# One node stage of a four-layer graph network: groups of seven tiles become a software pipeline of two-tile units

### What does this kernel compute?

```python
h_local = elu((agg + x).reshape(n, 256) + gat_b)
h_local = _layer_norm(h_local, ln_local_g, ln_local_b)
h_attn = _layer_norm(x + y[inv], ln_global_g, ln_global_b)
gate = sigmoid(h_local @ wl.T + h_attn @ wg.T)
h = gate * h_local + (1.0 - gate) * h_attn
ff = relu(h @ ff1_w.T + ff1_b) @ ff2_w.T + ff2_b      # 512 hidden features
return _layer_norm(h + ff, ln2_g, ln2_b)
...
x = _layernorm(x + _L1_gnn_ref(x, ...))                # no gain, no shift
```

### What was edited?

The stage is written anew. A unit is two tiles (25 units, the last of one tile), the loops are unrolled, and most buffers exist twice, so each engine works in one iteration on units of different age (`now` is the newest, `four` the oldest). The sum for `h_local` and the sum `h + ff + ff2_b` are made by TensorE, by products with the identity and with a row of ones. Gain and shift of the two first norms are applied by ScalarE as it copies the transposes out of PSUM; gate and blend then run with the features on the partitions, so `h` isn't transposed for the feed-forward products. ScalarE and VectorE share the norms in another way: 1/sqrt(v) is exp(-0.5 ln v) on ScalarE, the offset is a small operation on GpSimd, and ScalarE scales the rows. The sigmoid is exp(-ln(1 + exp(-x))). The diff is shown without the removed lines (they are in the functions above), the declaration of semaphores and the loads of weights.

```diff
--- before.py
+++ after.py
@@ -1625,201 +1625,368 @@
                     link(dve.reciprocal(rden[:, :, :], z[:, :, :]))
+PAIR_TILES = [(lo, min(2, T - lo)) for lo in range(0, T, 2)]
+NU = len(PAIR_TILES)
+class Norm:
+    def __init__(self, st, name, eps):
+        self.eps = eps
+        self.s6, self.mv = st.sb(f"{name}_s6", [P, 2, 2, 6]), st.sb(f"{name}_mv", [P, 2, 2, 2])
+        self.log, self.rstd, self.less = (st.sb(f"{name}_{x}", [P, 2, 2]) for x in ("log", "rstd", "less"))
+        self.seen, self.logged, self.rooted, self.set = (st.sem(f"{name}_{x}") for x in ("seen", "logged", "rooted", "set"))
+    def stats(self, link, u, rows, n):
+        dve, b = link.eng, u % 2
+        for i in range(n):
+            link.n += 1
+            dve.bn_stats(self.s6[:, b, i, :], rows[:, i, :]).then_inc(link.sem, 1)
+        dve.wait_ge(link.sem, link.n)
+        for i in range(n):
+            dve.bn_aggr(self.mv[:, b, i, :], self.s6[:, b, i, :]).then_inc(self.seen, 1)
+    def root(self, act, u, n, free):
+        b = u % 2
+        act.wait_ge(self.seen, 2 * u + n)
+        if u >= 2:
+            act.wait_ge(free, u - 1)
+        act.activation(self.log[:, b, 0:n], self.mv[:, b, 0:n, 1], ACT.Ln, bias=self.eps[:, 0:1]).then_inc(self.logged, 1)
+        act.wait_ge(self.logged, u + 1)
+        act.activation(self.rstd[:, b, 0:n], self.log[:, b, 0:n], ACT.Exp, scale=-0.5).then_inc(self.rooted, 1)
+    def offset(self, pool, u, n, free):
+        b = u % 2
+        pool.wait_ge(self.rooted, u + 1)
+        if u >= 2:
+            pool.wait_ge(free, u - 1)
+        for i in range(n):
+            last = pool.tensor_scalar(self.less[:, b, i:i + 1], self.mv[:, b, i, 0:1], -1.0, self.rstd[:, b, i:i + 1], ALU.mult, ALU.mult)
+        last.then_inc(self.set, 1)
+    def scale(self, act, u, to, rows, n, done):
+        b = u % 2
+        act.wait_ge(self.set, u + 1)
+        for i in range(n):
+            last = act.activation(to[:, i, :], rows[:, i, :], ACT.Identity, scale=self.rstd[:, b, i:i + 1], bias=self.less[:, b, i:i + 1])
+        last.then_inc(done, 1)
 def layer1_nodes(nc, c, acc, xr, rden, rank_i, y_seq, w, table):
     with Stage(nc, "node1") as st:
...
         FF = 2 * D
         MF = FF // P
+        RING = 4
         wl, wg = st.sb("wl", [P, KD, D]), st.sb("wg", [P, KD, D])
         f1, f2, f1b = st.sb("f1", [P, KD, FF]), st.sb("f2", [P, MF, D]), st.sb("f1b", [P, MF])
...
+        cols = {n: st.sb(n, [P, KD]) for n in ("ln_local_g", "ln_local_b", "ln_global_g", "ln_global_b")}
+        wide = {n: st.sb(n, [P, D]) for n in ("ln2_g", "ln2_b")}
+        gat_b, ff2_b = st.sb("gat_b", [1, 2, D]), st.sb("ff2_b", [1, D])
+        yg = st.sb("yg", [P, RING, 2, D])
+        sc, e, r, z, hl, hg, s = (st.sb(x, [P, 2, 2, D]) for x in ("sc", "e", "r", "z", "hl", "hg", "s"))
+        lT, gT, gate, hT = (st.sb(x, [P, 2, KD, 2, P]) for x in ("lT", "gT", "gate", "hT"))
+        rT = st.sb("rT", [P, 2, MF, 2, P])
+        p_a, p_l, p_g = st.ps("p_a", [P, 2, D]), st.ps("p_l", [P, KD, 2, P]), st.ps("p_g", [P, KD, 2, P])
+        p_gate = st.ps("p_gate", [P, KD, 2, P])
+        p_f = [st.ps(f"p_f{i}", [P, 2, 2, P]) for i in range(2)]
+        p_s = [st.ps(f"p_s{i}", [P, 2, D]) for i in range(2)]
...
+        def units(i, *lags):
+            return [i - lag if 0 <= i - lag < NU else None for lag in lags]
         with nc.Block() as block:
             @block.sync
             def _(sp):
...
+                for u in range(0, NU, 4):
+                    end = min(u + 4, NU)
+                    at = slice(2 * u, min(2 * end, T))
+                    sp.wait_ge(out_set, end)
+                    sp.dma_start(tiles_of(table)[:, at, :], xr[:, at, :]).then_inc(kept, 16)
+                sp.wait_ge(kept, 16 * -(-NU // 4))
             @block.gpsimd
             def _(pool):
...
+                def gather(u):
+                    lo, n = PAIR_TILES[u]
+                    if u >= RING:
+                        pool.wait_ge(hg_set, u - RING + 1)
+                    for i in range(n):
+                        pool.indirect_dma_start(out=yg[:, u % RING, i, :], out_offset=None, in_=y_seq,
+                                                in_offset=bass.IndirectOffsetOnAxis(ap=rank_i[:, lo + i:lo + i + 1], axis=0)).then_inc(y_got[u % RING], 16)
+                for u in range(RING - 1):
+                    gather(u)
+                for i in range(NU + 3):
+                    now, one, three, later = units(i, 0, 1, 3, 1 - RING)
+                    if one is not None:
+                        local.offset(pool, one, PAIR_TILES[one][1], hl_set)
+                    if three is not None:
+                        second.offset(pool, three, PAIR_TILES[three][1], s_set)
+                    if now is not None:
+                        glob.offset(pool, now, PAIR_TILES[now][1], hg_set)
+                    if later is not None:
+                        gather(later)
             @block.scalar
             def _(act):
...
+                def parts(u):
+                    lo, n = PAIR_TILES[u]
+                    return u % 2, lo, n
+                def scale_global(u):
+                    b, _, n = parts(u)
+                    if u >= 2:
+                        act.wait_ge(g_turned, u - 1)
+                    glob.scale(act, u, hg[:, b, :, :], yg[:, u % RING, :, :], n, hg_set)
+                def scale_local(u):
+                    b, _, n = parts(u)
+                    if u >= 2:
+                        act.wait_ge(l_turned, u - 1)
+                    local.scale(act, u, hl[:, b, :, :], z[:, b, :, :], n, hl_set)
+                def move(u, turned, moved, to, p, gain, shift):
+                    b, _, n = parts(u)
+                    act.wait_ge(turned, u + 1)
+                    if u >= 2:
+                        act.wait_ge(h_set, u - 1)
+                    for k in range(KD):
+                        last = act.activation(to[:, b, k, 0:n, :], p[:, k, 0:n, :], ACT.Identity, scale=gain[:, k:k + 1], bias=shift[:, k:k + 1])
+                    last.then_inc(moved, 1)
+                def scale_second(u):
+                    b, _, n = parts(u)
+                    if u >= 2:
+                        act.wait_ge(out_set, u - 1)
+                    second.scale(act, u, s[:, b, :, :], p_s[b], n, s_set)
+                def elu(u):
+                    b, _, n = parts(u)
+                    act.wait_ge(a_made, u + 1)
+                    if u >= 2:
+                        act.wait_ge(local.seen, 2 * u - 2)
+                    act.activation(e[:, b, 0:n, :], p_a[:, 0:n, :], ACT.Exp).then_inc(e_set, 1)
+                    act.activation(r[:, b, 0:n, :], p_a[:, 0:n, :], ACT.Relu).then_inc(e_set, 1)
+                def gates(u):
+                    b, _, n = parts(u)
+                    act.wait_ge(gated, u + 1)
+                    if u >= 2:
+                        act.wait_ge(h_set, u - 1)
+                    x = gate[:, b, :, 0:n, :]
+                    act.activation(x, p_gate[:, :, 0:n, :], ACT.Exp, scale=-1.0).then_inc(gate_part, 1)
+                    act.wait_ge(gate_part, 2 * u + 1)
+                    act.activation(x, x, ACT.Ln, bias=c.ones[:, 0:1]).then_inc(gate_part, 1)
+                    act.wait_ge(gate_part, 2 * u + 2)
+                    act.activation(x, x, ACT.Exp, scale=-1.0).then_inc(gate_set, 1)
+                def feed(u):
+                    b, _, n = parts(u)
+                    if u >= 2:
+                        act.wait_ge(s_made, u - 1)
+                    for m in range(MF):
+                        act.wait_ge(f_made, u * 2 + m // 2 + 1)
+                        act.activation(rT[:, b, m, 0:n, :], p_f[m // 2][:, m % 2, 0:n, :], ACT.Relu, bias=f1b[:, m:m + 1]).then_inc(f_set, 1)
+                size = lambda u: PAIR_TILES[u][1]
+                act.wait_ge(weights, 16 * loads + 1)
+                for i in range(NU + 4):
+                    now, one, two, three, four = units(i, 0, 1, 2, 3, 4)
+                    if four is not None:
+                        last_norm.root(act, four, size(four), out_set)
+                    if one is not None:
+                        scale_global(one)
+                        local.root(act, one, size(one), hl_set)
+                        move(one, g_turned, g_moved, gT, p_g, cols["ln_global_g"], cols["ln_global_b"])
+                        scale_local(one)
+                    if three is not None:
+                        second.root(act, three, size(three), s_set)
+                    if now is not None:
+                        elu(now)
+                    if three is not None:
+                        scale_second(three)
+                    if one is not None:
+                        move(one, l_turned, l_moved, lT, p_l, cols["ln_local_g"], cols["ln_local_b"])
+                    if now is not None:
+                        glob.root(act, now, size(now), hg_set)
+                    if one is not None:
+                        gates(one)
```

(191 more changed lines are left out.)

22 lines of the change are left out of this document (removed).

### Where does the old version spend its time?

How to read it: one execution, slowest core, us unless ns; L and a number is a source line. 1 busy time by engine, 2 the same in 40 slices (tenths; PEclk the granted TensorE clock), 3 DMA queues, 4 the chain that set the end, 5 groups by cost and what they waited for, 6 DMA issues and landing times. The chain is left out here.

```text
span 8777.8 us, 111367 instructions
## 1 busy us (share of the span) xinstructions
PE 5217.7 (59%) x16913; PEld 3418.7 (39%) x16914; DVE 5857.5 (67%) x11845; ACT 3431.2 (39%) x10745; POOL 5893.3 (67%) x5946
## 2 busy tenths in 40 slices
PE   0033155656576776577775656666667777677775
PEld 0021044445232333344443444444445444445443
DVE  9989644445699999766666864444446666655556
ACT  0001033333444444588883210000048888533333
POOL 4777777776788888577772117777427777377775
PEclk9999977777777777777777878778877777777777
DMA  1021133333100000344551003333225555354444
GB/s 31 1 20 39 50 105 105 105 105 111 41 10 10 14 10 8 92 133 132 132 132 51 25 29 105 105 105 105 75 80 133 133 133 133 93 134 131 130 130 118
DMA packets 383968, 731.14 MB, mean 83 GB/s; under 512 B 137089, under 2 KB 205074, under 8 KB 383186
## 3 DMA queue, kind: packets, MB, share of 16 engines
q0 software_dynamic: 254432, 564.71, 24.1%
q1 hardware_dynamic: 129394, 164.96, 6.7%
HBM read 672.47 MB, written 56.81 MB: 83 GB/s over the span
## 5 line engine op out<-in xcount | busy, mean ns | idle before, releaser
L730 POOL DMA_INDIRECT pass_g<-tab,pass_stage x3328 | 3167.6, 952 | 1190.8 <-issue 1009.7
L751 PE MATMUL pass_agg<-pass_msg,pass_oh 128*128 128x260 f32 (+2 forms) x6656 | 2519.5, 545 | 725.9 <-ACT pass_msg L692 521.6
L813 DVE TENSOR_TENSOR acc<-acc,pass_agg 128x260 f32 (+2 forms) x4160 | 1762.8, 424 | 1528.5 <-PE pass_agg L751 1090.4
L751 PEld LDWEIGHTS pass_agg<-pass_msg,pass_oh 128*128 128x128 f32 x6656 | 1711.0, 273 | 1409.4 <-ACT pass_msg L692 483.7
L692 ACT ACTIVATE pass_msg<-pass_g,pass_msg 128x64 f32<-128x64 f32 (+1 forms) x7488 | 1954.0, 351 | 10.1
L161 POOL DMA_INDIRECT by_dst<-mamba_spay,mamba_sidx x782 | 1022.3, 1307 | 255.4 <-issue 228.0
L730 POOL DMA_INDIRECT pass_g<-table,pass_stage x832 | 786.6, 945 | 269.2 <-issue 253.1
L199 POOL DMA_INDIRECT by_src<-place_spay,place_sidx x782 | 750.5, 960 | 309.8 <-issue 237.8
L751 PE MATMUL pass_agg<-pass_g,pass_oh 128*128 128x258 f32 x1664 | 562.2, 510 | 402.0 <-DMA pass_g<-tab,pass_stage 381.8
L739 PE MATMUL pass_ed<-pass_edb,pass_ohT 128*128 x2520 | 340.8, 185 | 772.7 <-issue 679.0
L1274 PE MATMUL mamba_pY<-mamba_hC,ident 128*128 128x448 f32 x896 | 535.2, 733 | 352.4 <-DVE mamba_hC L1564 352.3
(11 more groups left out here) (322 smaller groups left out, 6283.5 us busy)
## 6 DMA issues: line engine op xcount, KB each, us to landing
pass_row<-local_rows SPq DMA_DIRECT2D x318, 256.0 KB, 3.6
pass_g<-tab,pass_stage POOLq DMA_INDIRECT x3328
pass_g<-table,pass_stage POOLq DMA_INDIRECT x832
tab<-acc SPq DMA_DIRECT2D x14, 910.0 KB, 4.3
by_src<-place_spay,place_sidx POOLq DMA_INDIRECT x782
by_dst<-mamba_spay,mamba_sidx POOLq DMA_INDIRECT x782
tab<-acc SPq DMA_DIRECT2D x7, 899.5 KB
place_x_in<-in_x_dram SPq DMA_DIRECT2D x7, 896.0 KB, 5.2
```

The costliest lines, as they stand in the source:

```text
L730: pool.indirect_dma_start(out=g[:, k, j, 0:gw], out_offset=None, in_=table, in_offset=bass.IndirectOffsetOnAxis(ap=stage[:, k, j:j + 1], a ...
L751: pe.matmul(p_agg[j % 4][:, 0:mw], oh[:, k, j, :], msg[:, k % MD, j, 0:mw], start=True, stop=True).then_inc(agg, 1)
L813: dve.tensor_tensor(acc[:, tid, 0:mw], acc[:, tid, 0:mw], p_agg[j % 4][:, 0:mw], ALU.add).then_inc(added, 1)
```

### What were the times without the change?

| | |
|---|---|
| time, median of 3 runs | 8774.0 us (8772.69 to 8775.37) |
| the profiled execution | 8779.48 us, its span 8777.8 us |
| busy over the span | PE 5217.7 us (59%), DVE 5857.5 (67%), ACT 3431.2 (39%), POOL 5893.3 (67%) |
| first VectorE instruction of the stage's work (L1773) | at 4681.0 us |
| start of L1773 in the seventh round | at 5102.3 us |
| last normalization of the stage (L939, `xr<-node_h`), start of the last | at 5229.8 us |
| ScalarE table loads from 4500 to 5150 us | 24, of 1283 ns each |

### What was predicted before the run?

ScalarE was taken to bound the new stage at 28 us a unit: 700 us for 25 units plus 20 us, 720 against 555 us; 8774 + 165 gives about 8940 us, with 8850 to 9030 us 8 times in 10.

### What happened to the run time?

The kernel now needs 2.7% more time.

The kernel after takes 9007.7 us (median of 4 runs, 9002.2 to 9009.1) against 8773.4 us for the kernel before beside it: ratio 1.0266, 95% interval 1.0248 to 1.0283, that is 234 us or 2.7% slower.

What follows compares the result with a forecast made beforehand.

Steps and rivals of the forecast that it cites:

- The loads between Exp and Ln: On ScalarE in the new stage: five Ln per iteration, each between two Exp, give ten table loads of 1.28 us, 12.8 us.
- ScalarE's busy time: In each two-tile unit of the new stage: 12.8 us of activations and 12.8 us of table loads, 25.6 us.
- The hand-overs: ScalarE's unhidden waits within an iteration for transposes, sums and gate products: 2 to 3 us, making a unit 28 us.
- Filling and draining: At the ends of the new stage's pipeline: 20 us more on top of 700 us for 25 units.
- the stage before: The stage in the kernel before, from 4681 us to about 5235 us: 555 us.
- the price of TensorE's work: 34 products per unit at 0.44 us when TensorE runs on, 15 us, plus 1.5 us of transposes: 16.5 us.
- VectorE off the path: The change takes VectorE off the stage's critical path, leaving it about 11.5 us of work per two-tile unit.
- The way to a faster kernel: Ln and Exp share one table: TensorE limits, unit 18.5 us, stage 485 us, 8705 us; chance of faster 0.08.

### Why was the prediction right?

The forecast was 8940 us, slower, between 8850 and 9030 us; 9007.7 us came out. It rested on five points.

**The loads between Exp and Ln: right, and the main cause.** The prediction read from the scan stage before that the kernel loads a table at each change between Exp and Ln, counted five logarithms in an iteration, each between exponentials, and put ten loads or 12.8 us on ScalarE. The trace has exactly that: 250 loads of 1.283 us, 320.8 us. With one instruction more, which loads once the table set that holds both functions, the kernel takes 8855.0 us instead of 9007.7: the loads alone cost 152.7 of the 234 us, the largest part. While they stay, neither the sums on VectorE (8920.6 us) nor a better order of the work (TensorE makes an older unit's hidden products ahead of the newer one's gate products, and ScalarE and VectorE follow: 8947.8 us) brings back the time of before; the two together with the loads kept were not run. With this order and one table set the kernel took 8700.9 us, faster than the kernel before. The Trainium skill, ScalarE: Activation LUTs, section "Table sets: the hidden batching unit", says that a logarithm followed by an exponential costs one load, because one shipped set has both. By that rule the change would have had no reloads; the trace disagrees as long as the kernel doesn't name that set, and agrees once it does (one load in the stage).

**ScalarE's busy time: nearly right.** 25.6 us in a unit were forecast, 12.8 of loads and 12.8 of activations; it is busy for 78% of 30.7 us, 24.0 us. The loads are exact, and the activations are 11.2 us, 1.6 less than forecast. This error hid part of the next one.

**The hand-overs: too small, the step behind most of the 68 us by which the sum was too low.** The prediction added 2 to 3 us for what ScalarE waits for, without working it out, and got a unit of 28 us, a stage of 720 us and 165 us of loss. ScalarE waits 6.3 us in a unit: 3.5 for the sums, 2.2 for the gate's products, 0.6 for GpSimd's offset. The unit is 29.7 us on the mean, and 25 times the 1.7 us are 43 us. Filling and draining took 31 us (774 - 25 x 29.7) and not 20, and the stage before took 549 us and not 555; the last 8 us lie outside the stage. That the forecast came as near as this is in part luck, since the busy time was 1.6 us too high where the waits were over 3 us too low.

A good part of the mistake lies in the price of TensorE's work: 34 products of a unit at 0.44 us, the price when it runs on. The clock fell in TensorE's wait of 5.05 us for `hl`, which is 2.09 us without the loads, and it stayed low through the sums and the wait behind them. The three sums took 5.6 us at 1.2 GHz, right where ScalarE waits for them, and 2.9 us at 2.4 GHz in the kernel with one table set; by these two, an estimate, the clock alone made 2.7 of the 6.3 us. Over a unit TensorE is busy for 22.0 us (178.83/250 x 30.7) instead of the 16.5 us forecast. The loads aren't the only reason: without them a wait of 3.05 us was left, and the gate's products after it ran at 0.51. Where the waits were taken away, a unit of the same products took TensorE 17.0 us at 2.4 GHz.

**VectorE off the path: right, and worth nothing by itself.** It is busy for 10.3 us in a unit, as against the 11.5 us forecast, and in the middle of the stage neither ScalarE nor TensorE waits for it. The kernel before spent 20 us on two tiles (70.2 us for seven); the new stage would have to beat that, and TensorE's 16.5 us with two exposed waits (2.1 and 3.0 us even without the loads) can't. With the loads gone and the sum for `h_local` back on VectorE, a unit is 21.0 us and the kernel 8773.3 us, the time of before. So what the pipeline should bring was given back in three places: the loads (153 us), the sums on TensorE (82 to 87 us in the order of the diff, 34 us in the other once the loads are gone), and the order of the hand-overs (154 us once the loads are gone, 60 us with them). The order and the loads hide one another in part, so these don't simply add.

**The way to a faster kernel: named rightly.** The prediction said that without reloads, and with only 2 us of TensorE's waits exposed, a unit would take 18.5 us and the kernel 8705 us; with the waits of the order as it stands, about 5 us, near 8790 us. The kernel without reloads and with the waits reordered takes 8700.9 us. That this agrees to 4 us is in part luck: its unit is 17.6 us and its stage 466 us instead of 485, the stage before was 549 us and not 555, and behind the stage this kernel loses some 10 us again. In the order of the diff it takes 8855.0 us. The forecast's own terms give 16.5 + 5 = 21.5 us a unit, 557.5 us with 20 us of filling and draining, and so about 8777 us, not 8790. The waits came out as forecast (2.09 and 3.05 us); what was too low is TensorE's work, 18.9 us in a unit of 23.8 us instead of 16.5, by the low clock after the second wait.

### What carries over to other kernels?

Before a square root or a sigmoid is rewritten in Exp and Ln, count the changes between the two functions in the loop and look in a trace whether they share a loaded table; if they don't, name the set that holds both, or the cheap rewrite costs two loads for each logarithm, here ten in a unit. In a pipeline over engines, busy shares don't give the length of a round: list in order what each engine waits for, and put work of an older unit of data into each wait. Price TensorE's work at the clock that it will have after the waits of the new schedule, not at the one of an unbroken run.

### What did the runs show of the hardware that was not expected?

- A long wait of TensorE was paid twice. After 5.05 us idle the granted clock was 0.50 and the three sums took 5.6 us; after 2.09 us idle, in the kernel with one table set, it was 1.00 and they took 2.9 us. In that kernel the clock was 0.51 in the gate products after 3.05 us idle. With the waits reordered and one table set it was 1.00 over the 250 us in the middle of the stage. The Trainium skill, TensorE: Matmul & The Clock Gate, section "Part 1: The HAM clock gate", describes the same two levels, set by how busy the engine has just been; the trace agrees.
- The same 250 loads were worth 152.7 us in one order of the work (9007.7 to 8855.0 us) and 246.9 us in another (8947.8 to 8700.9 us).
- A table load cost its 1.283 us and nothing beside it: the activation before ends at 5004.47 us, the load runs from 5004.49 us, and the next activation starts at 5005.78 us. The Trainium skill, ScalarE: Activation LUTs, section "What ACT_TABLE_LOAD costs", adds a drain of about the same length to each change of set; no such gap is seen here.
- GpSimd's operation on one element for each partition took 264 ns on the mean for two of the norms and 603 ns for the norm of `h_local`, where ScalarE waits 0.6 us in each unit. The same operation changes with the schedule: with the work reordered and the loads kept, all three took 264 to 265 ns (and ScalarE still waited 0.7 us there), and with one table set and the sums on VectorE they took 281, 500 and 714 ns. Why was not tried.
